# Transposing a chunk's own features on TensorE instead of by DMA in two layers of a four-layer graph network

## The edit

In passes 1 and 2 the DMA transposes, the tile `own`, and VectorE's add are taken out. TensorE transposes the chunk's own features instead, by 16 matmuls of 128 columns by the float16 identity (4 tiles x 2 feature blocks x high and low, the two parts summed in PSUM banks 4 and 5), behind group 1 of the chunk. ScalarE copies those banks to the first half of `T_sb` in a second `evac` for each chunk, behind the staging of group 11; it waits for the projection of the chunk before. `EVACS` counts two copies a chunk in passes 1 and 2.

```diff
-    EVACS = [0, 1, 1, 1]
+    EVACS = [0, 2, 2, 1]
...
-                def transpose_own(c):
-
-                    if l == 1:
-                        sp.wait_ge(parts_in[c], 16)
-                    else:
-                        sp.wait_ge(split_done, NT + (c + 1) * TPC)
-                    wait(sp, own_added, (l - 1) * NC + c)
-                    sp.dma_start_transpose(own.rearrange("p t h k n -> p (t h k) n"),
-                                           parts[:, c * TPC:(c + 1) * TPC, :, :].rearrange("p j h f -> p (j h f)"))\
-                      .then_inc(own_in, 16)
...
-                if l in (1, 2):
-                    sp.wait_ge(own_added, l * NC)
                 reload(l, NC - 1)
...
-                def evac(c, s):
-
-                    wait(act, out_ready, c * TPC + (l - 1) * NT)
-                    act.wait_ge(group_done, c * GROUPS + (staged(l) + GROUPS))
-                    k = 2 if l in (1, 2) else 0
-                    copy(T_sb[:, k:k + 2, :], ps[:, 2 * s:2 * s + 2, :]).then_inc(evac_done, 1)
+                def evac(c, e, s):
+
+                    if e == 0:
+                        wait(act, out_ready, c * TPC + (l - 1) * NT)
+                    if l in (1, 2) and e == 0:
+                        act.wait_ge(ht1_ready, c + (NC * (l - 1) + 1))
+                        bank = 4
+                    else:
+                        act.wait_ge(group_done, c * GROUPS + (staged(l) + GROUPS))
+                        bank = 2 * s
+                    copy(T_sb[:, 2 * e:2 * e + 2, :], ps[:, bank:bank + 2, :]).then_inc(evac_done, 1)
...
                     stage_groups(c, staged, 12)
+                    if EVACS[l] == 2:
+                        evac(c, 0, s)
                     stage_groups(c, 12, 14)
...
-                    evac(c, s)
+                    evac(c, EVACS[l] - 1, s)
...
                             stage_groups(0, g + 1, g + 2)
+                        if g == GROUPS // 2 + 2:
+                            evac(0, 0, 0)
                     stage_groups(1, 0, 4)
-                    evac(0, 0)
+                    evac(0, 1, 0)
...
-                def add_own(c):
-
-                    n = (l - 1) * NC + c
-                    dve.wait_ge(own_in, (n + 1) * 16)
-                    wait(dve, out_ready, n * TPC)
-                    nc.vector.tensor_tensor(T_sb[:, 0:FB, :].rearrange("p k (t n) -> p t k n", t=TPC),
-                                            own[:, :, 0, :, :], own[:, :, 1, :, :], ALU.add).then_inc(own_added, 1)
...
+                def own_features(c):
+
+                    for t in range(TPC):
+                        for f in range(FB):
+                            for h in range(2):
+                                ins = mm(ps[:, 4 + f, t * P:(t + 1) * P],
+                                         parts[:, bass.ds(c * TPC + t, 1), h, f * P:(f + 1) * P].rearrange("p a f -> p (a f)"),
+                                         ident16[:, :], start=(h == 0), stop=(h == 1), skip_group_check=True)
+                    ins.then_inc(ht1_ready, 1)
...
                     pe.wait_ge(evac_done, c * EVACS[l] + (EVAC_BASE[l] + EVACS[l]))
-                    if l in (1, 2):
-                        pe.wait_ge(own_added, (l - 1) * NC + c + 1)
...
                     if not first:
+                        if l in (1, 2):
+                            pe.wait_ge(evac_done, c * 2 + (EVAC_BASE[l] - 1))
                         if c >= 2:
                             pe.wait_ge(evac_done, c * EVACS[l] + (EVAC_BASE[l] - EVACS[l]))
                     for g in range(GROUPS // 2):
                         main(c, s, g, first)
+                        if g == TPC // PANELS - 1 and l in (1, 2):
+                            own_features(c)
```

More of the change, by code:

```diff
@@ L130, in gnn_stack @@
         w3t_sb = part3[:, 0:FB, :]
-        own = part3[:, :, :].rearrange("p t f -> p (t f)").bitcast(f16).rearrange("p (t h k n) -> p t h k n", t=TPC, h=2, k=FB)
         a_sb = sb("a_sb", [P, FB, 2], f32)
@@ L194, in gnn_stack @@
         panel_ready, group_done = sem("panel_ready"), sem("group_done")
-        own_in, own_added = sem("own_in"), sem("own_added")
-        evac_done, out_ready = sem("evac_done"), sem("out_ready")
+        ht1_ready, evac_done, out_ready = sem("ht1_ready"), sem("evac_done"), sem("out_ready")
         out_used = [sem(f"out_used{l}") for l in range(4)]
@@ L364, in refill @@
                     load_x(x_in if l == 0 else xs, c + 2, s)
-                def transpose_own(c):
-                    if l == 1:
-                        sp.wait_ge(parts_in[c], 16)
-                    else:
-                        sp.wait_ge(split_done, NT + (c + 1) * TPC)
-                    wait(sp, own_added, (l - 1) * NC + c)
-                    sp.dma_start_transpose(own.rearrange("p t h k n -> p (t h k) n"),
-                                           parts[:, c * TPC:(c + 1) * TPC, :, :].rearrange("p j h f -> p (j h f)"))\
-                      .then_inc(own_in, 16)
-                if l in (1, 2):
-                    transpose_own(0)
-                    transpose_own(1)
                 for r in range(0, H - 1):
@@ L384, in _ @@
                             refill(2 * r + s, s, r)
-                        if l in (1, 2):
-                            transpose_own(2 * r + s + 2)
                 for c in range(4):
@@ L1116, in post @@
                         ins.then_inc(diag_done, 1)
-                def add_own(c):
-                    n = (l - 1) * NC + c
-                    dve.wait_ge(own_in, (n + 1) * 16)
-                    wait(dve, out_ready, n * TPC)
-                    nc.vector.tensor_tensor(T_sb[:, 0:FB, :].rearrange("p k (t n) -> p t k n", t=TPC),
-                                            own[:, :, 0, :, :], own[:, :, 1, :, :], ALU.add).then_inc(own_added, 1)
                 ch = Chain(0, 0)
-                if l in (1, 2):
-                    add_own(0)
                 for c in range(NC):
                     post(c, c % 2, c // 2, ch)
-                    if l in (1, 2) and c + 1 < NC:
-                        add_own(c + 1)
                 ch.end(1)
```

## The program it belongs to

```python
h = jnp.maximum(_layernorm(x), 0.0)
x = x + leaky_relu(A_norm @ concat(h[:2048] @ weightr, h[2048:] @ weightd) + bias)   # layer 0
h = jnp.maximum(_layernorm(x), 0.0)
g = relu(concat([h, adj @ h], axis=1) @ W1)                                          # layer 1a
x = x + relu(concat([g, adj @ g], axis=1) @ W2)                                      # layer 1b
h = jnp.maximum(_layernorm(x), 0.0)
x = x + relu((D^-1/2 (adj + I) D^-1/2 @ h) @ W.T + b)                                # layer 2
h = jnp.maximum(_layernorm(x), 0.0)
x = x + elu(concat([attention @ h, negative_attention @ h], axis=1) @ wtrans)        # layer 3
```

## The kernel as it stood

| what | value |
|---|---|
| time, median of 3 (lowest to highest) | 2243.61 us (2241.81 to 2246.49) |
| profiled execution, its own time | 2246.49 us |
| its span in the profile | 2244.6 us |
| mean granted TensorE clock | 0.983 |
| TensorE busy (matmul) | 2097.2 us (93%) |
| TensorE busy (weight load, overlaps) | 1521.9 us |
| VectorE busy | 1459.6 us (65%) |
| ScalarE busy | 1461.8 us (65%) |
| share of the chain that ended last: TensorE, VectorE, DMA, ScalarE | 81%, 9%, 5%, 3% |

### One profiled run, no edit

How to read it: one execution, slowest core, us unless ns; L and a number is a source line. 1 busy time by engine, 2 the same in 40 slices (tenths; PEclk the granted TensorE clock), 3 DMA queues, 4 the chain that set the end, 5 groups by cost and what they waited for, 6 DMA issues and landing times.

```text
span 2244.6 us, 27220 instructions
## 1 busy us (share of the span) xinstructions
PE 2097.2 (93%) x10740; PEld 1521.9 (68%) x10740; DVE 1459.6 (65%) x2382; ACT 1461.8 (65%) x1744; POOL 2.1 (0%) x12
## 2 busy tenths in 40 slices
PE   2678999999999999999998969999999999999998
PEld 2556887455555555545545448888888888888886
DVE  5677388100014243434347889999999999999774
ACT  5556665555447655565664368869696969697963
POOL 0000000000000000000000000000000000000000
PEclk9899999999999999999999989999999999999999
DMA  9899225211031212411124554626262626271300
GB/s 310 295 314 305 95 86 170 66 38 38 19 104 37 75 54 60 122 54 57 57 77 139 188 186 142 225 94 222 96 211 94 221 83 236 75 244 57 113 19 10
DMA packets 186271, 285.67 MB, mean 127 GB/s; under 512 B 39968, under 2 KB 112416, under 8 KB 177952
## 3 DMA queue, kind: packets, MB, share of 16 engines
q1 hardware_dynamic: 177696, 275.54, 37.7%
q10 hardware_dynamic: 8448, 8.39, 1.2%
HBM read 241.96 MB, written 33.55 MB: 123 GB/s over the span
## 4 chain that ended last, share of the span: by engine, by line
PE 81%; DVE 9%; DMA 5%; ACT 3%; issue 2%; SPq 0%; DVEq 0%; POOL 0%; ACTq 0%
PE ps L1543 39%; PE ps L1451 29%; PE ps L1468 6%; DMA work<-in_adj_t 4%; PE ps L1338 3%; PE ps L1434 1%; ACT big L497 1%; PE ps L1404 1%; PE ps L1391 1%; DVE feat L1170 1%; DMA feat<-in_adj 1%; DVE stat L1078 1%; DVE work L1077 1%; DVE work L1073 1%; DVE work L1067 1%
## 5 line engine op out<-in xcount | busy, mean ns | idle before, releaser
L497 ACT ACTIVATE work<-big 128x1024 bf16<-128x1024 uint8 x460 | 481.8, 1054 | 330.0 <-PE ps L1451 307.6
L1451 PE MATMUL ps<-work,feat 128*128 128x512 bf16 x3072 | 670.5, 380 | 7.0 <-DVE feat L1018 4.3
L1451 PEld LDWEIGHTS ps<-work,feat 128*128 128x128 f16 x3072 | 301.2, 98 | 370.1 <-issue 8.8
L1543 PE MATMUL ps<-big,work 128*128 128x257 f32 x2048 | 451.3, 381 | 17.9 <-ACT work L780 17.9
L1543 PE MATMUL ps<-big 128*128 128x257 f32 x2048 | 449.4, 380 | 3.4 <-ACT big L780 3.4
L1543 PEld LDWEIGHTS ps<-big,work 128*128 128x128 f32 x2048 | 388.7, 190 | 73.9 <-issue 18.7
L1543 PEld LDWEIGHTS ps<-big 128*128 128x128 f32 x2048 | 388.3, 190 | 59.4 <-ACT big L780 4.2
L1338 PE MATMUL ps<-feat,work 128*128 128x256 f16 x2048 | 240.6, 278 | 14.3 <-DVE work L952 6.9
L1338 PEld LDWEIGHTS ps<-feat,work 128*128 128x128 bf16 x2048 | 202.2, 100 | 50.6 <-DVE work L952 11.8
L780 ACT ACTIVATE work<-work 128x2048 f32<-128x2048 f32 x64 | 122.2, 1909 | 87.5 <-DVE work L1272 87.5
L772 ACT ACTIVATE big<-feat 128x512 f32<-128x512 f32 x256 | 163.1, 709 | 15.5 <-PE ps L1543 15.5
(11 more groups left out here) (163 smaller groups left out, 1440.9 us busy)
## 6 DMA issues: line engine op xcount, KB each, us to landing
work<-in_adj_t SPq DMA_DIRECT2D x128, 512.0 KB, 4.9
feat<-in_adj SPq DMA_DIRECT2D x64, 1024.0 KB, 7.2
big<-in_adj_t SPq DMA_DIRECT2D x64, 1024.0 KB, 5.3
h_spill<-work SPq DMA_DIRECT2D x32, 512.0 KB, 4.3
feat<-h_spill SPq DMA_DIRECT2D x32, 512.0 KB, 4.9
x_spill<-work SPq DMA_DIRECT2D x24, 512.0 KB, 3.0
work<-in_x SPq DMA_DIRECT2D x16, 512.0 KB, 5.6
work<-x_spill SPq DMA_DIRECT2D x16, 512.0 KB, 4.4
```

The costliest lines, as they stand in the source:

```text
L497: return nc.scalar.activation(out_, in_, ACT.Copy, **kw)
L1451: ins = mm(ps[:, bank + f, :], parts[:, j, h, f * P:(f + 1) * P], stage[:, g % STAGES, jj, :], start=(fresh and h == 0), stop=(end and h = ...
L1543: ins = mm(ps[:, 4 * s + t, 0:YW], quads[k % RING][:, jj, t * P:(t + 1) * P], Yb[:, j, s, :], start=(j == 0), stop=(j == NT - 1), skip_gro ...
```

## Timing with the edit

Run time went up by 0.65%.

The changed kernel takes 2259.09 us (median of 4 runs, 2254.31 to 2263.52) against 2244.27 us before (median of 4). The ratio is 1.0065, with a 95% interval of 1.0043 to 1.0089, so that it is slower by some 15 us (10 to 20 us by the interval).

The account below looks back on a forecast made before the run. The prediction took TensorE to bound the kernel in passes 1 and 2; 2243.6 us before plus about 15 us for 256 added matmuls, with nothing counted for ScalarE's copies or the removed work, gave 2259 us, between 2254 and 2264 us.

Parts of the forecast that it names:

- TensorE sets the pace in passes 1 and 2: In stretches of passes 1 and 2, TensorE is busy 80.00 of 80 and 100.00 of 100 us, ScalarE 54 to 55%.
- The main cause: In passes 1 and 2, TensorE gets 16 more matmuls of 128 columns a chunk, 256 in all, costing about 15 us.
- The price: Each added TensorE matmul costs 54 to 62 ns, the pace of the same kind in a tight row.
- What goes away is worth nothing: VectorE's add, 16 times 1.2 us, and the transposing DMA are off TensorE's path; no TensorE idle time is put down to them.
- the case in which the removal would have bought them back: All 7.8 us of TensorE's idle time returns, half the transposes hide: 2243 us; faster by over 0.2% 2%, within 0.2% 3%.
- ScalarE's 16 more copies cost nothing: Copies of 1009 ns stand where ScalarE waits for group 8 anyway, finishing before the four-stage ring runs dry; counted as nothing.
- The worry that the first chunk of pass 2 would slip: ScalarE's copy might slip and cost up to a few us, above all there, where ScalarE also splits features.
- The sum: The time before plus the added matmuls, nothing for the removed work or the copies: 2243.6 + 15 = 2259 us.

## Afterwards

### Why the prediction was right

**TensorE sets the pace in passes 1 and 2: right.** It was argued from TensorE being busy in all of two stretches (80.00 of 80 us, 100.00 of 100 us) at full granted clock. The chain of waits shows it in the sharpest form: before the change a chunk is 34.53 us of TensorE's matmuls without one gap, and after it 35.43 us, still without one (but for holes of missing records).

**The main cause: 256 matmuls of 128 columns put on the engine that is full, 14 to 16 us: right, but for one row in sixteen.** The kernel is slower because TensorE, which sets the pace, has these matmuls to do as well. In the trace 16 of them, one chunk's row, take 0.89 us in one piece of the chain, 55.6 ns each. The prediction counted all 256 as paid. The chain of waits has 15 of the 16 rows, 13.4 us: in the first chunk of pass 1 TensorE waits for the features in any case, and the row there shortened that wait from 2.75 to 1.86 us and cost nothing. With only these matmuls taken out of the changed kernel (its result then lacks the chunk's own features) the time was that of before (2246.21 against 2246.82 us, ratio 1.0000, 0.9991 to 1.0009). With only these matmuls added to the kernel before, its DMA transposes and VectorE's add kept, the ratio was 1.0064 (1.0051 to 1.0076), that of the whole change being 1.0065 (1.0043 to 1.0089). With each row done twice over, the kernel took 2275.00 us, ratio 1.0115 to before, or 22 to 29 us more by the interval; 15 rows at 1.79 us are 26.9 us. This is shown, not only argued.

The price was taken from the pace of rows of such matmuls elsewhere in the same trace (54 to 62 ns), and not from the duration of one. The middle of that is a little high: measured in the chain it is 55.6 ns. Busy time divided by count, as the price was worked out, takes in the end of the last matmul of a row, and gives 66 ns for the new rows of 16 (16.9 us for 256). One of the new matmuls is listed with 219 ns and its weight load with 98 ns; 256 times the first would have been 56 us and 256 times the second 25 us. Both overlap with their neighbours. The Trainium skill, page "TensorE: Matmul & The Clock Gate", section "Wait — 56ns, not 53.3ns?", gives 55.6 ns at 128 columns and 215.7 ns at 512 from start to start at the full clock; this case's trace agrees, with 0.89 / 16 = 55.6 ns and 27.63 / 128 = 215.9 ns.

**What goes away is worth nothing: right.** VectorE lost 17.8 us of busy time with its 16 adds, and the DMA 33,000 packets with its transposes. With both out, the copies of ScalarE in and the new matmuls left out, the time was that of before, 2246.21 against 2246.82 us. TensorE's waits in these passes, 4.3 us on VectorE's split and 3.5 us on ScalarE's copy of the sums, stayed at 4.3 and 3.4 us. So the case in which the removal would have bought them back (2243 us) did not come: neither the add nor the transposes caused those waits.

**ScalarE's 16 more copies cost nothing: right, and for the reason given.** The copy must wait for the projection of the chunk before, as that reads the same half of `T_sb`. Before the change ScalarE waited 7.58 us at this place for TensorE, to stage the next group (timeline; in brackets its idle time and what ended it):

```profile
578.06 1.06 ACT L497 ACTIVATE work<-big 128x1024 bf16<-128x1024 uint8 x1 [7.58 <-PE ps L1451]
```

Here is ScalarE behind one such projection in the changed kernel, where L477 is both its copy and its staging, L1453 the projection and L1428 the matmul of the neighbour sums:

```profile
574.75 4.91 PE L1453 MATMUL ps<-work 128*128 128x256 f32 x22
...
579.70 1.02 ACT L477 ACTIVATE work<-ps 128x1024 f32<-128x1024 f32 x1 [5.85 <-PE ps L1453]
579.71 10.52 PE L1428 MATMUL ps<-work,feat 128*128 128x512 bf16 x48
581.42 1.06 ACT L477 ACTIVATE work<-big 128x1024 bf16<-128x1024 uint8 x1 [0.70 <-PE ps L1428]
```

The copy begins when the projection ends, and is over 0.70 us before TensorE has finished the group that ScalarE must wait for before it can stage the next one. It fits into the wait that was there before: 5.85 + 1.02 + 0.70 us are its 7.58 us. That this is a matter of place and not of ScalarE's load (busy for 56 to 57% of such stretches) was shown by moving the copy ahead of the staging of groups 8 to 11: the same work then made TensorE wait 2.29 us behind each of 14 projections, and the kernel took 2294.62 us (ratio to before 1.0207). The worry that the first chunk of pass 2 would slip did not come true either: the 16 transposes there take the same 0.89 us on the chain, and TensorE has no new wait there.

**The sum.** 2243.6 + 15 = 2259 us was forecast, and 2259.1 us measured. That the two meet to 0.1 us is luck: runs of one kernel here spread over 5 to 9 us, the interval of the difference is 10 to 20 us, and what the chain of waits supports is 13.4 us, 1.6 us under the forecast of 15. Of these, 0.9 us are the row that hid in a wait, and the rest is the pace, 55.6 ns against the 59 ns that 15 us imply.

### What to carry to other kernels

Where the chain of waits is one unbroken row of one engine, an instruction added to that engine is paid in full, at its pace in a row and not at the duration of one. Work taken off the engines and queues beside it was worth nothing here. Handing a transpose from a DMA queue with room to a full TensorE is such a trade. Look for the places where the row is broken: the one row of transposes that stood ahead of a wait cost nothing. An added instruction on an engine with room was free only where it stood at a point at which that engine waits anyway, with the ring ahead of it filled: look at its place in the order and at the wait around it, not at the engine's busy share.

### What the runs showed of the hardware

The matmuls of 128 columns ran at 55.6 ns each, although each comes with a new 128x128 weight load that is listed with 98 ns: in a row of 16, and of 32 (1.79 / 32 = 55.9 ns), the pace was shorter than one load is listed with, so that the loads overlap their neighbours, and changing over from and to matmuls of 512 columns added nothing that the chain shows (0.90 us more per chunk for 0.89 us of transposes).

The Trainium skill, page "TensorE: Matmul & The Clock Gate", section "Back-to-back issue gap", gives about 81 ns at 128 columns and about 131 ns at 512 for streams of weight loads and matmuls. This case's trace differs on both, 55.6 and 215.9 ns, and the measurement decides; at 81 ns the 256 transposes would have been 21 us by an estimate from that page.

Taking out 33,279 DMA packets, those under 512 B (39,968 to 6,688), changed nothing in TensorE's pace: 27.63 us for 128 matmuls of the neighbour sums with the DMA transposes running, and the same chunk period of 34.53 us without them.

TensorE's granted clock differed behind the wait at the start of pass 1. These are 2 us from 396 us on, before and after the change (the clock is the third number from the end):

```profile
396.00:398.00 2.00, 2.00 (x6) 0.76 (x5) 1.83 (x5) 1.83 (x5) 0.00 (x0) 0.50 0.00 0
396.00:398.00 2.00, 1.95 (x10) 0.87 (x9) 1.67 (x6) 2.00 (x5) 0.00 (x0) 1.00 0.00 0
```

In the two traces in which TensorE waited 2.75 us there (the kernel before, and the changed one without the transposes) the clock behind the wait fell to 0.50, the lower level of 1.2 GHz, and the next 160 matmuls took 36.39 us in the first of them instead of 34.5 us at the pace of 215.9 ns. In the four in which the transposes had shortened the wait to 1.87 us or less it stayed at 1.00. At the start of pass 2 the clock fell in the kernel before and in the changed kernel alike. Whether the shorter wait kept the clock up at the start of pass 1 was not tested.
